# A transformer block on 64 token rows: a small first load, work moved between engines, and a new order of rounds and transposes

### What does this kernel compute?

```python
h = level_emb[levels] * 0.15                      # (64, 128, 256) f32
# attention: q, k, v of quantize(layernorm(h)); quantize rounds to 1/16, clipped to 8 bits
attn = quantize(softmax(quantize(quantize(q) @ quantize(k).T * D ** -0.5)))
h = h + quantize(attn @ quantize(v)) @ quantize(Wproj).T + bproj
x = layernorm(h)
logits = x @ gate_w.T + gate_b                    # best 2 of 8 kept, softmax over them
h = h + sum_e gate[e] * (x @ expert_w[e] + expert_b[e])
```

### What was edited?

- Layer norm 1's embedding load has 32 rows; a second one, with four copies, is made on the sync engine's queue for the residual.
- `hb` (embedding plus bias) is computed by GpSimd, and ScalarE then takes its mean off, ahead of the exponentials; before, VectorE computed `hb`, ScalarE centred the bias alone, and GpSimd added the parts.
- ScalarE turns `xq8` into `xq`, after its work on `wk`. Its rounding of `wv` comes before the scores.
- VectorE takes `levT` and the offsets before `xqT`; the key blocks come between `past` and `bsel`.
- GpSimd multiplies tile 1's exponentials by the counts, in two halves.
- ScalarE moves 14 of tile 0's 16 groups (12 before). VectorE computes `result(1)` before `move(0, 3)`.
- `expand` goes over the high and low parts outside of the halves and waits for the low part only ahead of it. `experts(0, 0, k1)` and `logits(0)` come before `heads_down(1)`, `last_expert(1, 1)` before `expand(0, 3)`.

```diff
 sync:
+    sp.dma_start(emb4[:, :], emb.rearrange("(a l) c -> a l c", a=1).broadcast_to([4, L, C])).then_inc(emb4_in, 16)
     sp.dma_start(w_f["v"][:, :, :], wvT).then_inc(w_in["v"], 16)
...
 gpsimd:
-    p.tensor_scalar(embc[:, :], emb_s[:, :], mv1[:, 0:1], SCALE_EMB, ALU.subtract, ALU.mult).then_inc(embc_ready, 1)
+    p.tensor_scalar(embs[:, :], emb4[:, :], SCALE_EMB, None, ALU.mult).then_inc(embs_ready, 1)
...
     pool.wait_ge(onehot_ready, 2)
-    p.tensor_tensor(hbc[:, :], embc[:, :], bpc[:, :], ALU.add).then_inc(hbc_ready, 1)
+    p.tensor_tensor(hb[:, :], embs[:, :], bp[:, :], ALU.add).then_inc(hb_ready, 1)
     def one_block(blk):
+        pool.wait_ge(ex_ready, NT * (blk + 1))
+        pool.wait_ge(cnt2_ready, blk + 1)
+        for half in range(2):
+            if half == 0:
+                pool.wait_ge(ext_ready, blk + 1)
+            else:
+                pool.wait_ge(pc_ready, 2 * NT * blk + 2)
+            hs = slice(half * H // 2, (half + 1) * H // 2)
+            p.tensor_tensor(ext[:, 1, hs], ex[:, 1, hs], cnt2[:, 1:2, :].broadcast_to([128, H // 2, L]), ALU.mult)\
+                .then_inc(ext1_ready, 1)
...
 scalar:
-    act.dma_start(emb_s[:, :], emb.rearrange("(a l) c -> a l c", a=1).broadcast_to([4, L, C])).then_inc(emb_in, 16)
+    act.dma_start(emb_s[:, :], emb).then_inc(emb_in, 16)
...
     to_bf16("k")
+    act.wait_ge(xq8_ready, 1)
+    a.activation(xq[:, :], xq8[:, :], ACT.Copy, scale=1 / QF).then_inc(xq_ready, 1)
     to_int8("q")
     to_bf16("q")
-    a.activation(bp_copy[:, :], bp[:, :], ACT.Copy, scale=-1 / C, accum_out=bp_mean[:, :]).then_inc(bp_mean_ready, 1)
...
-    a.activation(bpc[:, :], bp[:, :], ACT.Identity, bias=bp_mean[:, :]).then_inc(bpc_ready, 1)
+    to_int8("v")
     act.wait_ge(s_ps, 1)
...
-    to_int8("v")
+    act.wait_ge(hb_ready, 1)
+    a.activation(hb_copy[:, :], hb[:, :], ACT.Copy, scale=-1 / C, accum_out=hb_mean[:, :]).then_inc(hb_mean_ready, 1)
+    act.wait_ge(hb_mean_ready, 1)
+    a.activation(hbc[:, :], hb[:, :], ACT.Identity, bias=hb_mean[:, :]).then_inc(hbc_ready, 1)
...
 vector:
-    v.tensor_scalar(xq[:, :], xq8[:, :], 1 / QF, None, ALU.mult).then_inc(xq_ready, 1)
...
-    v.scalar_tensor_tensor(hb[:, :], emb_s[:, :], SCALE_EMB, bp[:, :], ALU.mult, ALU.add).then_inc(hb_ready, 1)
...
-    dve.wait_ge(ex_ready, n)
-    v.tensor_tensor(ext[:, t], ex[:, t], c, ALU.mult).then_inc(ext_ready, 1)
-    dve.wait_ge(ext_ready, n)
+    if t == 0:
+        c = cnt2[:, t:t + 1, :].broadcast_to([128, H, L])
+        dve.wait_ge(cnt2_ready, blk + 1)
+        dve.wait_ge(ex_ready, n)
+        v.tensor_tensor(ext[:, t], ex[:, t], c, ALU.mult).then_inc(ext_ready, 1)
+        dve.wait_ge(ext_ready, blk + 1)
+    else:
+        dve.wait_ge(ext1_ready, 2 * (blk + 1))
...
 moves:
-    return n % 4 < 3 if n < QG * ROUNDS else n % 2 == 0
+    return n % 4 < (4, 4, 4, 2)[n // 4] if n < QG * ROUNDS else n % 2 == 0
...
     bias(1)
+    result(1)
     move(0, 3)
-    result(1)
...
 tensor, expand:
     if t == 0:
-        pe.wait_ge(low_ready, blk + 1)
+        pe.wait_ge(high_ready, blk + 1)
...
-    for half in range(2):
-        for n, rows in enumerate(parts):
+    for n, rows in enumerate(parts):
+        if n == 1:
+            pe.wait_ge(low_ready, blk + 1)
+        for half in range(2):
             for i in range(QG):
...
-                ins = mm(..., start=(n == 0), stop=(n == len(parts) - 1), skip_group_check=True)
+                ins = mm(..., start=(n == 0 and half == 0), stop=(n == len(parts) - 1), skip_group_check=True)
...
 tensor, order:
     project(0)
+    experts(0, 0, k1)
+    logits(0)
     if first:
         pe.wait_ge(deep_ready, 1)
     heads_down(1)
-    experts(0, 0, k1)
-    logits(0)
...
     last_expert(1, 0)
+    last_expert(1, 1)
     expand(0, 3)
-    last_expert(1, 1)
```

More of the change, by code:

```diff
@@ L95, in layer_kernel @@
         tok = sb("tok", [B, N], I32)
-        emb_s = sb("emb_s", [128, C])
+        emb_s = sb("emb_s", [L, C])
+        emb4 = sb("emb4", [128, C])
         bp = sb("bp", [128, C])
@@ L130, in layer_kernel @@
         pick = sb("pick", [128, GB, N])
-        st1, mv1 = sb("st1", [128, 6]), sb("mv1", [128, 2])
+        st1, mv1 = sb("st1", [L, 6]), sb("mv1", [L, 2])
         ve1, rs1 = sb("ve1", [L, 1]), sb("rs1", [L, 1])
@@ L144, in layer_kernel @@
         v_blk = sb("v_blk", [128, H4, 4, D], BF16)
+        embs = sb("embs", [128, C])
         hb = sb("hb", [128, C])
[L146 to L149, removed]
+        hb_copy = sb("hb_copy", [128, C])
+        hb_mean = sb("hb_mean", [128, 1])
         hbc = sb("hbc", [128, C])
@@ L222, in layer_kernel @@
         X_BANK = (0, 3, 4, 2), (1, 5, 6, 7)
-        tok_in, emb_in, bp_in = sem("tok_in"), sem("emb_in"), sem("bp_in")
+        tok_in, emb_in, emb4_in, bp_in = sem("tok_in"), sem("emb_in"), sem("emb4_in"), sem("bp_in")
         w_in = {n: sem(f"w{n}_in") for n in "kqvp"}
@@ L236, in layer_kernel @@
         rs1_ready, rs2_ready = sem("rs1_ready"), sem("rs2_ready")
+        embs_ready, hb_ready, ext1_ready = sem("embs_ready"), sem("hb_ready"), sem("ext1_ready")
         dve_s = sem("dve_s")
         ident_ready, identF_ready = sem("ident_ready"), sem("identF_ready")
-        hb_ready, selF_ready = sem("hb_ready"), sem("selF_ready")
-        ve1_ready, xq_ready, xqT_ready = sem("ve1_ready"), sem("xq_ready"), sem("xqT_ready")
+        selF_ready = sem("selF_ready")
+        ve1_ready, xq8_ready, xqT_ready = sem("ve1_ready"), sem("xq8_ready"), sem("xqT_ready")
         lev_ready, used_ready, flag_ready, sid_ready = (
@@ L265, in layer_kernel @@
         cntB_ready, cnt2_ready = sem("cntB_ready"), sem("cnt2_ready")
-        bp_mean_ready, bpc_ready, embc_ready, hbc_ready = (
-            sem("bp_mean_ready"), sem("bpc_ready"), sem("embc_ready"), sem("hbc_ready"))
+        xq_ready, hb_mean_ready, hbc_ready = sem("xq_ready"), sem("hb_mean_ready"), sem("hbc_ready")
         ex_ready, z8_ready, zq_ready, xT_ready = sem("ex_ready"), sem("z8_ready"), sem("zq_ready"), sem("xT_ready")
@@ L383, in _ @@
                    allow_small_or_imprecise_dtypes=True).then_inc(scol_ready, 1)
-            pool.wait_ge(emb_in, 16)
-            p.tensor_scalar(embc[:, :], emb_s[:, :], mv1[:, 0:1], SCALE_EMB, ALU.subtract, ALU.mult).then_inc(embc_ready, 1)
-            pool.wait_ge(embc_ready, 1)
-            pool.wait_ge(bpc_ready, 1)
+            pool.wait_ge(emb4_in, 16)
+            p.tensor_scalar(embs[:, :], emb4[:, :], SCALE_EMB, None, ALU.mult).then_inc(embs_ready, 1)
+            pool.wait_ge(embs_ready, 1)
+            pool.wait_ge(bp_in, 16)
             pool.wait_ge(onehot_ready, 2)
-            p.tensor_tensor(hbc[:, :], embc[:, :], bpc[:, :], ALU.add).then_inc(hbc_ready, 1)
+            p.tensor_tensor(hb[:, :], embs[:, :], bp[:, :], ALU.add).then_inc(hb_ready, 1)
             def one_block(blk):
+                pool.wait_ge(ex_ready, NT * (blk + 1))
[8 more added lines that the diff above has]
+                        .then_inc(ext1_ready, 1)
                 for t in range(NT):
@@ L422, in _ @@
             to_bf16("k")
+            act.wait_ge(xq8_ready, 1)
+            a.activation(xq[:, :], xq8[:, :], ACT.Copy, scale=1 / QF).then_inc(xq_ready, 1)
             to_int8("q")
             to_bf16("q")
-            act.wait_ge(bp_in, 16)
-            a.activation(bp_copy[:, :], bp[:, :], ACT.Copy, scale=-1 / C, accum_out=bp_mean[:, :]).then_inc(bp_mean_ready, 1)
             act.wait_ge(k_ps, 1)
@@ L434, in _ @@
             a.activation(qb[:, :, :], q8[:, :, :], ACT.Copy, scale=1 / QF).then_inc(qb_ready, 1)
-            act.wait_ge(bp_mean_ready, 1)
-            a.activation(bpc[:, :], bp[:, :], ACT.Identity, bias=bp_mean[:, :]).then_inc(bpc_ready, 1)
+            to_int8("v")
             act.wait_ge(s_ps, 1)
@@ L579, in _ @@
             need(s2)
-            v.tensor_scalar(ve1[:, :], mv1[0:L, 1:2], EPS / SCALE_EMB ** 2, QF ** -2, ALU.add, ALU.mult).then_inc(ve1_ready, 1)
+            v.tensor_scalar(ve1[:, :], mv1[:, 1:2], EPS / SCALE_EMB ** 2, QF ** -2, ALU.add, ALU.mult).then_inc(ve1_ready, 1)
             dve.wait_ge(scan_const, 2)
@@ L590, in _ @@
             dve.wait_ge(rs1_ready, 1)
-            x1 = mark(v.tensor_scalar(xq8[:, :], emb_s[0:L, :], mv1[0:L, 0:1], rs1[:, :], ALU.subtract, ALU.mult))
+            v.tensor_scalar(xq8[:, :], emb_s[:, :], mv1[:, 0:1], rs1[:, :], ALU.subtract, ALU.mult).then_inc(xq8_ready, 1)
             m1 = mark(v.reduce_max(lev_max[:, :], scan_out[:, :, 1], AX.X))
-            need(x1)
-            v.tensor_scalar(xq[:, :], xq8[:, :], 1 / QF, None, ALU.mult).then_inc(xq_ready, 1)
             need(m1)
             v.tensor_scalar(used[:, :], lev_max[:, :], 1.0, None, ALU.add).then_inc(used_ready, 1)
+            dve.wait_ge(levT_ps, 1)
+            v.tensor_copy(levT[:, :], ps_levT).then_inc(levT_ready, 1)
+            dve.wait_ge(off_ps, 1)
+            o1 = mark(v.tensor_tensor(span[:, :], ps_off, turn[:, :], ALU.add))
```

(27 more changed lines are left out.)

### Where does the old version spend its time?

One profiled execution on the slowest core, in us unless ns is written; L12 is line 12 of the kernel. 1 busy time (PEld: TensorE's weight loads), 2 busy tenths in 40 slices (PEclk: granted clock), 3 DMA queues, 4 the chain that ended last, 5 costly groups with the idle time before them and its releaser, 6 DMA issues.

```text
span 62.3 us, 980 instructions
## 1 busy us (share of the span) xinstructions
PE 36.5 (59%) x295; PEld 21.0 (34%) x295; DVE 41.3 (66%) x142; ACT 25.2 (40%) x61; POOL 7.4 (12%) x22
## 2 busy tenths in 40 slices
PE   0000014578998959999997979999948760000000
PEld 0000003453752616353592625436555540000000
DVE  2900898988987995899988899668637995000000
ACT  0340990868466305352200646481637693000000
POOL 5160199040000004000300000000000000000000
PEclk9999999999999999999999999999999999555555
DMA  0299639981000004520000069899889899989950
GB/s 0 43 298 286 228 127 377 421 360 76 11 0 0 11 24 142 145 37 0 0 0 0 0 237 382 329 377 346 309 329 381 325 377 384 379 313 389 372 191 18
DMA packets 6893, 12.50 MB, mean 201 GB/s; under 512 B 1180, under 2 KB 1508, under 8 KB 6884
## 3 DMA queue, kind: packets, MB, share of 16 engines
q1 hardware_dynamic: 6608, 12.00, 53.0%
q10 hardware_dynamic: 276, 0.39, 1.9%
HBM read 3.99 MB, written 8.40 MB: 199 GB/s over the span
## 4 chain that ended last, share of the span: by engine, by line
DVE 37%; PE 30%; DMA 9%; issue 6%; DVEq 1%
DMA emb_s<-in_emb 9%; PE ps L1095 7%; DVE stage L818 7%; PE ps L1057 6%; PE ps L1068 3%; PE ps L876 3%; DVE acc L784 2%; DVE onehot L606 2%; PE ps L982 1%; DVE p L677 1%; DVE den L671 1%; DVE scan_out L585 1%; DVE xq L594 1%; PE ps L901 1%; PE ps L1044 1%
## 5 line engine op out<-in xcount | busy, mean ns | idle before, releaser
L501 ACT ACTIVATE stage<-ps 128x512 f32<-128x512 f32 x20 | 10.5, 596 | 6.4 <-PE ps L1095 6.3
L1057 PE MATMUL ps<-ews,xT 128*128 128x512 f32 x24 | 12.8, 625 | 0.1
L818 DVE COPY stage<-ps 128x512 f32<-128x512 f32 x12 | 7.7, 684 | 3.0 <-PE ps L1095 2.9
L881 PE MATMUL ps<-ident,lev 64*128 64x64 bf16 x1 | 0.2, 208 | 8.9 <-DVE lev L589 8.9
L1095 PE MATMUL ps<-res,pick 32*128 32x256 f32 x64 | 4.3, 394 | 1.5 <-issue 0.8
L1068 PE MATMUL ps<-ews,xT 128*128 128x256 f32 x16 | 4.3, 398 | 0.0
L1057 PEld LDWEIGHTS ps<-ews,xT 128*128 128x128 f32 x24 | 3.7, 189 | 1.6 <-issue 1.1
L1095 PEld LDWEIGHTS ps<-res,pick 32*128 32x128 f32 x64 | 3.2, 191 | 2.6 <-issue 1.6
L784 DVE SCALAR_TENSOR_TENSOR acc<-ps,gate_x,acc 128x256 f32<-128x256 f32 x8 | 3.5, 477 | 0.3 <-PE ps L1057 0.3
L1095 PE MATMUL ps<-res_part,pick 32*128 32x256 f32 x64 | 3.0, 305 | 0.7 <-issue 0.4
L1095 PEld LDWEIGHTS ps<-res_part,pick 32*128 32x128 f32 x64 | 2.3, 192 | 3.4 <-ACT stage L501 1.9
(11 more groups left out here) (175 smaller groups left out, 76.9 us busy)
## 6 DMA issues: line engine op xcount, KB each, us to landing
out<-stage SPq DMA_DIRECT2D x32, 256.0 KB, 3.1
ews<-in_ew SPq DMA_DIRECT2D x4, 512.0 KB, 8.9
levB<-lev_dram SPq DMA_DIRECT2D x8, 64.0 KB, 2.0
wk_f<-in_wkT SPq DMA_DIRECT2D x1, 256.0 KB, 4.8
wv_f<-in_wvT SPq DMA_DIRECT2D x1, 256.0 KB, 5.1
wq_f<-in_wqT ACTq DMA_DIRECT2D x1, 256.0 KB, 5.4
wp_f<-in_wpT SPq DMA_DIRECT2D x1, 256.0 KB, 5.6
emb_s<-in_emb ACTq DMA_DIRECT2D x1, 128.0 KB
```

The costliest lines, as they stand in the source:

```text
L501: a.activation(stage[:, b0:b0 + 2, :].rearrange("p b c -> p (b c)"), x_bank(t, r, i), ACT.Copy).then_inc(act_staged, 1)
L818: v.tensor_copy(at, x_bank(t, r, i)).then_inc(dve_staged, 1)
L1057: ins = mm(bank[Y_BANK[s][0]], xT[:, t, k, :], ews[:, n, k, :], start=(k == 0), stop=(k == KC - 1))
```

### What were the times without the change?

| | before |
|---|---|
| median of 3 runs (lowest to highest) | 64.68 us (64.26 to 64.74) |
| the profiled execution: its own time / its span | 64.21 us / 62.3 us |
| VectorE busy / TensorE / ScalarE / GpSimd | 41.3 / 36.5 / 25.2 / 7.4 us |
| written to HBM | 8.40 MB |
| longest share of the chain that ended last by line | load of `emb_s` 9%, expansion 7.3%, moves by VectorE 6.6% |

### What happened to the run time?

The kernel now needs 4.8% less time.

The changed kernel takes 61.33 us (median of 10 runs, 60.78 to 61.79) against 64.34 us of the kernel before on the same chip (10 runs, 64.12 to 64.74). The ratio is 0.9517, with a 95% interval of 0.9485 to 0.9549: 3 us, or about 5%, faster. The profiled execution took 61.65 us and has a span of 59.8 us; the span before was 62.3 us.

What follows compares the result with a forecast made beforehand. Bound by the store queue from the first store on and, before it, by a chain through VectorE starting at the embedding load; 1.3 + 0.7 + 0.3 + 0.5 = 2.8 us gave 61.9 us, range 60.6 to 63.2 us.

Steps and rivals of the forecast that it cites:

- The front of the kernel: Up to the softmax: the small load removes most of VectorE's 3.21 us wait; 1.3 us left after 0.8 us given back.
- Tile 1's multiplication on GpSimd: On VectorE's chain: tile 1's multiplication, 0.67 us, goes to an idle GpSimd, counted as 0.7 us.
- The expansion's start on the high part: At the expansion: starting on the high part hides most of the low part's 0.43 us, about 0.3 us.
- The stores were to be better fed: From the first store on: earlier results of tile 1 keep the stores better fed, about 0.5 us.
- The strongest case against the forecast: At exponentials and stores: late load or bias costs 1.1 us, four moves starve stores, about 64.6 us; within 1%: 0.08.

### Why was the prediction right?

The main cause is the small first load. With the large load (four copies, 128 rows) put back into the changed kernel, and nothing else undone, it took 64.55 us, 1.0039 (0.9997 to 1.0081) of the kernel before; with the small load alone (and the residual's path that goes with it) put into the kernel before, it took 61.75 us beside 63.88 us, a ratio of 0.9639 (0.9585 to 0.9693). VectorE had stood idle for 3.21 us until the load landed; in the changed kernel its statistics, the first operation on the load, start 3.34 us earlier. The small load differs from the large one in two ways, 32 KB instead of 128 KB and a landing in sixteen parts instead of four; which of the two counts for more no run separates.

The forecast of 61.9 us (60.6 to 63.2) held the measured 61.33 us, and its path was right: the load at the front of VectorE's chain, and an end that moves with the first store. That it came so close was partly luck: three of its four terms were off in size, one of them in sign, and their errors cancelled for the most part.

- The front of the kernel was to bring 1.3 us at the softmax: the load's wait, held back by `wk`, the weight that ScalarE rounds first, which was to land at 6.2 us as before, less 0.8 us for taking the mean off the residual ahead of the exponentials. The exponentials came 2.44 us earlier. The 0.8 us was right in size: `lsel`, VectorE's last input to the scores, came 3.22 us earlier and the exponentials 2.44 us. What failed was that `wk` would land as before, as if the load beside it didn't count. `wk` was there at 5.4 us. In the kernel before, twelve of its sixteen parts had landed by 4.68 us, and the last four came with the four parts of the large load, at 6.08 to 6.20 us; that quarter of `wk` was held up beside the four copies. `wq`, the next weight, landed 3.0 us after its issue instead of 5.4 us, and was issued 0.98 us sooner, since ScalarE's queue was busy with the small load for 0.39 us instead of 1.35 us. With the 128 KB of copies moved back ahead of `wq`, and the small load still small, `wq` was the late one: the exponentials started 0.63 us later, and the kernel took 62.80 us.
- Tile 1's multiplication on GpSimd was to bring 0.7 us, and did: what starts earlier by 2.46 us just ahead of the product (the int8 rounding of tile 0's attention output) starts earlier by 3.16 us behind it. With the product back on VectorE the first store came 0.63 us later and the kernel took 62.01 us.
- The expansion's start on the high part was to bring 0.3 us. The traces show no gain from it. TensorE did start the expansion 3.56 us earlier than before, half a microsecond more than VectorE's work on the two parts. But ScalarE, which moves the first bank, has tile 1's gating exponential ahead of its moves, and that waited for VectorE until 31.77 us; the first move followed at 31.88 us. In the kernel before it was the same: exponential at 34.86 us, first move at 34.98 us. Either way the first move followed 0.1 us behind the start of that exponential. The term was read from the operation that ended sooner, not from the wait that ended last. No run undid this part by itself.
- The stores were to be better fed, for 0.5 us. They were fed worse: from the first store to the end it took 27.3 us instead of 26.7 us. With ScalarE moving 14 of tile 0's 16 groups this stretch was 27.3 to 27.4 us in five traces; with 12 groups and the old order it was 26.7 to 26.8 us in three. The changed kernel with the old moves and the old order took 60.56 us, a ratio of 0.9463 (0.9418 to 0.9509) to the kernel before; with the old order alone 61.57 us, 0.9608 (0.9539 to 0.9677). VectorE, freed of one move in each of the first three rounds, only waited longer for TensorE (2.9 us in place of 0.3 us ahead of the expert sums). In the changed kernel the fourth round of moves slipped to 10.1 us behind the first, from 9.1 us, and the stores fell to 158 GB/s for 2 us. With the old order and 14 groups the fourth round came in time, but VectorE's two moves of it (1.29 us, where 12 groups leave it one of 0.69 us) stood ahead of tile 1's result. The new order with 12 groups was not run.

In the profiled executions the terms add up to the result: 2.4 us at the exponentials and 0.7 us at the product make the 3.1 us at the first store, less 0.6 us behind it, 2.5 us of span. The medians differ by 3.0 us; the two profiled executions are not the median ones, and the balance leaves that half a microsecond open. The other parts (rounding `xq` on ScalarE, levels and offsets ahead of the transposes) were not run each by itself. Taken together, they show in the changed kernel with the counts back on VectorE beside the kernel with the load alone: its first store came 0.45 us sooner (33.12 against 33.57 us), although `wk` landed half a microsecond later in it. That is little more than the 0.3 us by which the first store differs among the three kernels that have the whole front of the change (32.20 to 32.49 us). The times say more: with the load alone the kernel took 61.75 us, and with all of the change but the moves and the order at the end 60.56 us on the same chip. Of these 1.2 us the multiplication has 0.7; some 0.5 us is left for the other parts together, the earlier start of the expansion among them.

The strongest case against the forecast was that a late bias or second load would hold the exponentials up and the moves would starve the stores, to 64.6 us. Both losses are there, 0.8 and 0.6 us, but the front's 3.2 us outweighs them, and the first has another cause than a late load: the second load had landed by 6.9 us and the bias by 7.7 us, and GpSimd then stood idle for 2.29 us ahead of adding the two, because the program makes it wait for VectorE's second one-hot product, as it did before. Before, only the matmuls behind needed the result; now the exponentials stand behind it on ScalarE. What is to be had without that wait was not run.

### What carries over to other kernels?

Look at what the first wait of the longest chain really needs: here 32 of 128 rows, and the rest could come by a second load that nothing waits for yet. When a load shrinks, reckon anew when the loads beside and behind it land, since the next wait of the chain is one of them, and look at the parts in which they land: four late parts of sixteen hold a whole load up. When an operation is put ahead of the critical one on an engine, look at what it waits for itself. Where stores bound the end, work taken off an engine pays only if the next store comes sooner; follow the stores from the first to the last and look for the stretch in which they run dry.

### What did the runs show of the hardware?

- The load with four copies, 128 KB, took 5.62 us from issue to landing in the kernel before, while the one of 32 KB took 1.8 us in the changed kernel, and the 256 KB of `wk` 4.8 and 4.0 us in these two. The Trainium skill's page "DMA: Bandwidth & Descriptors" (section "Anatomy of one DMA — SWDGE (gpsimd) path") gives about 2.0 us plus the bytes at 436 GB/s, for loads issued by GpSimd; an estimate by it is 2.1 us for 32 KB and 2.3 us for 128 KB. The small load's 1.8 us lies 0.3 us under its estimate, the large one's 5.62 us 3.3 us above. Both were issued by ScalarE, with the loads of the weights under way beside them. The large one landed in four parts and the small one in sixteen; how the 5.62 us divide among the size, the four parts and the weights no run here shows.
- `v_blk`, a product of two SBUF operands on VectorE, took 0.79 us while GpSimd multiplied its second half, and 0.42 us in the kernel that leaves the product to VectorE. The Trainium skill's page "SBUF — State Buffer" (section "SBUF: two separate sides") says that a VectorE operation with two SBUF inputs and a GpSimd operation that reads SBUF exclude each other for a whole instruction. The 0.37 us more is in keeping with that; GpSimd's own spans are too rough to see the end of a wait in.
- A load's four copies cost the load beside them. In the kernel before the last four parts of `wk` landed 1.4 us behind its other twelve (6.08 against 4.68 us), with the large load put back 2.2 us (6.46 against 4.30 us), and with the copies ahead of `wq` 0.9 us (5.38 against 4.52 us). In the five kernels with the copies behind `wk` on the sync engine's queue the same gap is 0.01 to 0.11 us. That the four late parts go the way of the copies is inferred from their number and their times.
- The matmuls of the mean (four of 128x128) took 0.39 us in the changed kernel, and 0.63 us in the one with the copies ahead of `wq`. Both speeds occur in one trace. In the changed kernel one and the same matmul reads:

```profile
16.24 0.63 PE L893 MATMUL ps<-ones,ident 128*128 128x512 bf16 x1
...
17.20 0.39 PE L893 MATMUL ps<-ones,ident 128*128 128x512 bf16 x1
```

  The trace's records of the granted clock begin between the two, at 16.82 us, with 1.00, the higher level of 2.4 GHz. The 1.00 that the windows show for the time ahead of the first record is no record. In the kernel with the copies ahead of `wq` the records begin at 20.38 us, behind its two groups of matmuls of the mean. In all eight traces these matmuls take 0.63 us ahead of the first record and 0.39 us behind it, so TensorE ran slower up to there, which fits the lower level of 1.2 GHz. The first record lies between 16.82 us and 22.48 us. In the changed kernel and in the one with the counts back on VectorE, whose exponentials start within 0.1 us of each other, it lies at 16.82 and 18.66 us, so it moves by almost 2 us with the same loads in both. The 0.6 us or so that the kernel with the copies ahead of `wq` lost behind its exponentials was lost at these matmuls; in its other executions the first record may lie elsewhere.
